# Attention scores as three fp32r passes over high and low parts of the rotated q and k, with the split on VectorE

## The chip, the cores and the metric

The kernel runs on one NeuronCore of a Trainium2 chip. The metric is the device time of one execution in microseconds (us); before the change its median over three runs is 1100.25 us (1099.61 to 1100.65). The engines are named as in the profile: PE is TensorE (PEld its weight loads), DVE is VectorE, ACT is ScalarE, POOL is GpSimd, SP is SyncE, which issues DMAs.

## The reference

The program is one transformer layer with adaptive normalisation on x of shape (4, 512, 512), fp32 throughout. The part that matters is the attention: 16 heads of 32 columns, q and k rotated in pairs of columns, a full softmax that is masked only afterwards.

```python
h = _layernorm(x, axis=-1) * (1 + ca) + sa
q = (h @ Wq + bq).reshape(Bsz, Tl, NH, HS).transpose(0, 2, 1, 3)
k = (h @ Wk + bk).reshape(Bsz, Tl, NH, HS).transpose(0, 2, 1, 3)
v = (h @ Wv + bv).reshape(Bsz, Tl, NH, HS).transpose(0, 2, 1, 3)
q, k = apply_rope(q), apply_rope(k)
attn = jnp.einsum('bhqd,bhkd->bhqk', q, k) * scale
attn = jax.nn.softmax(attn, axis=-1) * tril[None, None, :, :]
out = jnp.einsum('bhqk,bhkd->bhqd', attn, v)
x = x + ga * (out.transpose(0, 2, 1, 3).reshape(Bsz, Tl, h) @ Wo + bo)
```

A second normalisation and a feed-forward part with Hadamard transforms follow. They are not touched.

## The kernel before

There are three stages: attention, the output projection with the second normalisation, and the feed-forward part (FFN). Each engine has its own instruction list, written out by hand, with semaphores between the lists. Every engine works its list in order.

The attention stage goes over 16 values of m: four batches b times four groups g of four heads, m = 4b + g. A group of four heads fills the 128 partitions, 32 for each head, with q and k transposed (columns of the head on partitions, 512 positions along the free dimension). Each m has four rounds q = 0 to 3, one for each block of 128 query positions, so there are 64 rounds. A round, by engine:

- PE: `scores(m, q)` (line 397) makes four matmuls, one for each head, on four groups of 32 rows of the array, into four PSUM banks. It waits for all exponentials of the round before. Then come the transposes of the round before's probabilities (`probs_transposes`, line 421), a portion of a projection for a later m (`project`, line 348: three fp32r passes hi-hi, lo-hi, hi-lo), the sums over v (`sums`, line 412), and the transposes of the round's own first probabilities. In rounds listed in `NORM_AT` it also transposes a block of the next batch's normalised input.
- DVE: four reduces for the negated maximum (line 773), then what the round has beside them: at q = 0 the reciprocal of the sums (`inverse`) and for the next m's q the pair swap and the product with the sines (`rope_swap`, `rope_sin`, lines 678 and 682); at q = 2 the same for k; at q = 3 `normalize_output`; and in some rounds (g, q) of the first three batches the next batch's normalisation: `normalize` at (0,1), the split into high and low parts (`split_norm`, lines 668 and 670) once at (1,1) and at (1,3) and twice at (2,1), and statistics for the batch after that at (3,2) and (3,3) of the first two batches. `gates` runs once, at (2,0) of the last batch.
- ACT: evacuations of transposed probabilities (line 560) and of projections (`evac_qk`, line 529), four exponentials (line 582).
- POOL: four masks (line 852) for the round before, `rope_cos` (line 837) at even q and `rope_add` (line 843) at odd q for the next m, between the second and the third mask; then one or two butterflies of a Hadamard transform of the FFN's weights (`fly`, line 867) from (0,3) on in each batch, two at (1,1), (2,1) and (3,1).

Before the loop, DVE makes the low parts of the three weights (`split_lo`, line 641). The one for v stands behind the rotation of the first m's q and k, and PE's projection of v waits for it. PE's list then has that projection, a projection of q for m = 1, and the first scores.

The rotation before the change: `rope_cos` writes raw times cosines into `qk_rot` (two buffers, by m), the shuffle and the sines work in `qk_swap`, and `rope_add` adds `qk_swap` to `qk_rot` in place. The scores read `qk_rot` as fp32.

Of the kernel before, what the change touches and what calls it, by code (L numbers as in the profile page):

```python
# [20 lines left out]
F32 = mybir.dt.float32  # L21
F32R = mybir.dt.float32r
ALU = mybir.AluOpType
# [3 lines left out]
P = 128  # L27
B = 4
T = 512
H = 512  # L30
NT = T // P
KB = H // P
NH = 16
HS = H // NH
HG = P // HS
# [101 lines left out]
def stage_attention(nc, a, sem, bank, t):  # L137
# [7 lines left out]
    with ctx:  # L145
        def sb(name, shape, dt=F32):
            return ctx.enter_context(nc.sbuf_tensor(name, shape, dt))
# [3 lines left out]
        rope = [sb(f"rope_{n}", [P, T]) for n in ("cos", "sin")]  # L151
# [6 lines left out]
        ht = (t["pair_x"], [sb(f"ht_odd_{part}", [P, KB, T], F32R) for part in ("hi", "lo")])  # L158
        qk_raw = sb("qk_raw", [P, 2, T])
        qk_swap = sb("qk_swap", [P, 2, T])  # L160
        qk_rot = sb("qk_rot", [P, 2, 2, T])
        v_wide = sb("v_wide", [P, T])
        v_sb = sb("v_sb", [P, 2, NT, P])
        probs = sb("probs", [P, HG, T])
# [19 lines left out]

        names = ("w_loaded0 w_loaded1 w_loaded2 tables_loaded w_split_hi w_split_lo x_loaded stats_done aggr_done "
                 "vareps_done rstd_done normed pr_done pr_free turned turn_free ht_hi_done ht_split swapped "
                 "sin_done cos_done rotated sc_done neg_max_done "
                 "exp_done masked av_done vo_free inv_done wide_done attn_stored0 attn_stored1 "
                 "ot_loaded ot_hi_done ot_split wo_loaded wo_hi_done wo_split out_scale_loaded gate_chain gates_ready "
                 "gates_stored ident_loaded rows_loaded scale_rows_loaded mod_loaded had_loaded cols_psum cols_done silu_done c_zero "  # L190
# [2 lines left out]
        s = {n: sem("b_" + n) for n in names.split()}  # L193
# [30 lines left out]
        def pr_use(kind, m):  # L224

            return 3 * m + "qkv".index(kind)
# [104 lines left out]
        def _(pe):  # L331
# [56 lines left out]
            def scores(m, q):  # L388


                if m or q:
                    pe.wait_ge(s["exp_done"], m * U + q * HG)
                if q == 0:
                    pe.wait_ge(s["rotated"], 2 * m + 2)
                for h in range(HG):
                    hs = slice(h * HS, (h + 1) * HS)
                    ins = nc.tensor.matmul(s_bank[h][:], qk_rot[hs, m % 2, 0, q * P:(q + 1) * P], qk_rot[hs, m % 2, 1, :],  # L397
                                           start=True, stop=True)
                ins.then_inc(s["sc_done"], 1)

            def sums(m, pair):
# [236 lines left out]
        def _(dve):  # L638
            def split_lo(w):
                dve.wait_ge(s["w_split_hi"], w + 1)  # L640
                nc.vector.tensor_tensor(w_lo[w][:], w_raw[w], w_hi[w][:].bitcast(F32), ALU.subtract).then_inc(s["w_split_lo"], 1)
# [31 lines left out]
            def rope_swap(m, which):  # L673
                waits = [(s["pr_free"], pr_use("qk"[which], m) + 1)]
                if m:
                    waits.append((s["rotated"], 2 * (m - 1) + which + 1))
                wait_apart(dve, s["dve_passed"], *waits)
                nc.vector.stream_shuffle(qk_swap[:, which, :], qk_raw[:, which, :], swap_pairs).then_inc(s["swapped"], 1)

            def rope_sin(m, which):  # L680
                dve.wait_ge(s["swapped"], 2 * m + which + 1)
                nc.vector.tensor_tensor(qk_swap[:, which, :], qk_swap[:, which, :], rope[1][:],
                                        ALU.mult).then_inc(s["sin_done"], 1)

            def inverse(m):

# [65 lines left out]
            rope_sin(0, 0)  # L752
            rope_swap(0, 1)
            rope_sin(0, 1)
            split_lo(2)

            dve.wait_ge(s["had_loaded"], 16)
# [7 lines left out]
            for m in range(M):  # L765
                b, g = divmod(m, G)
                ahead = b < B - 1
                for q in range(NT):
# [5 lines left out]
                                                negate=True).then_inc(s["neg_max_done"], 1)  # L774
                    if q == 0 and m:
                        inverse(m - 1)
                    if q == 3 and m:
                        normalize_output(m - 1)
                    if q == 0 and m < M - 1:
# [41 lines left out]
        def _(pool):  # L821
# [9 lines left out]
                nc.gpsimd.tensor_tensor(rstd[:], var_eps[:], t["neg_half"][:], ALU.pow).then_inc(s["rstd_done"], 1)  # L831

            def rope_cos(m, which):
                pool.wait_ge(s["pr_free"], pr_use("qk"[which], m) + 1)
                if m >= 2:
                    pool.wait_ge(s["sc_done"], (m - 1) * NT)
                nc.gpsimd.tensor_tensor(qk_rot[:, m % 2, which, :], qk_raw[:, which, :], rope[0][:],
                                        ALU.mult).then_inc(s["cos_done"], 1)

            def rope_add(m, which):  # L840
                pool.wait_ge(s["sin_done"], 2 * m + which + 1)
                pool.wait_ge(s["cos_done"], 2 * m + which + 1)
                nc.gpsimd.tensor_tensor(qk_rot[:, m % 2, which, :], qk_rot[:, m % 2, which, :], qk_swap[:, which, :],
                                        ALU.add).then_inc(s["rotated"], 1)

            def mask(uu):
# [30 lines left out]
            for m in range(M):  # L877
                b, g = divmod(m, G)
                for q in range(NT):
                    u0 = m * U + q * HG  # L880
                    if u0:
                        mask(u0 - 4)
                        mask(u0 - 3)
                    if m < M - 1:
                        (rope_cos, rope_add)[q % 2](m + 1, q // 2)
                    if u0:
                        mask(u0 - 2)
                        mask(u0 - 1)
                    if m == 0 and q == 0:
                        power(1)  # L890
                    if b < B - 2 and (g, q) == (3, 3):
                        power(b + 2)
                    if (g, q) in FLY_AT:
                        for i in FLY_AT[g, q]:
                            fly(b, i)
# [709 lines left out]
```

## Time and profile before

| | |
|---|---|
| median of three runs | 1100.25 us (1099.61 to 1100.65) |
| the profiled execution | 1099.73 us, span 1097.3 us |
| mean granted clock of PE | 0.971 of full speed |
| busy share of the span | PE 93%, PEld 69%, DVE 57%, ACT 43%, POOL 28% |
| chain that ended last, by line | 1433 32%, 1451 15% (FFN matmuls) |

The span is what the profiler saw of one execution; the time is a little longer. The attention stage lies between about 44 us (first scores) and 420 us, the FFN after 538 us. A busy PE is not PE at its peak, because matmuls are pipelined and their ends are modelled. In a line of the timeline the first two numbers are start and duration in us; "x4" means four instructions of the kind merged into one piece; a bracket gives the idle time ahead of it and whose work ended that.

### The profile page before, as it was taken

To read this page: it belongs to the slowest core of one execution; us is meant where nothing else is said; L and a number is where in the kernel's file an instruction comes from. 1 tells how busy PE (TensorE), PEld (TensorE's weight loads), DVE (VectorE), ACT (ScalarE), POOL (GpSimd) and SP (SyncE) were. 2 spreads that over 40 slices of the span, in tenths; PEclk is the share of its full clock that TensorE was granted. 3 is DMA by queue.
4 is the path that set the end of the run, shared out by engine and by line. 5 is a ranking of instruction groups with operands and counts; after the bars stand their busy time and mean duration, and the time that the engine had idled before them with its cause. 6 is when DMAs were issued, how large, how long until landed. Compare 5 with 4: busy or idle time off the path is not lost.

```text
span 1097.3 us, 15515 instructions
## 1 busy us (share of the span) xinstructions
PE 1017.8 (93%) x5637; PEld 760.8 (69%) x5637; DVE 626.0 (57%) x1042; ACT 473.7 (43%) x1089; POOL 311.3 (28%) x421
## 2 busy tenths in 40 slices
PE   4699999999999887996699999999999999999997
PEld 2466666666666544773488888888888888888886
DVE  4667777886776754465334444344444444444588
ACT  3389889888988784556211111111111111111100
POOL 1457757766765652562400000000000000000000
PEclk9889999999999987998799999999999999999999
DMA  7201132120121003631320010100101001000042
GB/s 285 85 1 49 49 112 73 50 87 11 59 93 44 11 11 131 234 134 40 109 83 20 1 39 20 39 20 1 39 20 38 21 1 39 20 1 1 9 162 78
DMA packets 29635, 63.57 MB, mean 58 GB/s; under 512 B 1836, under 2 KB 6256, under 8 KB 28024
## 3 DMA queue, kind: packets, MB, share of 16 engines
q1 hardware_dynamic: 26744, 56.27, 14.6%
q10 hardware_dynamic: 2688, 6.29, 1.5%
q8 instruction: 45, 0.74, 0.3%
q14 instruction: 30, 0.25, 0.1%
q0 software_dynamic: 128, 0.03, 0.0%
HBM read 45.80 MB, written 16.79 MB: 57 GB/s over the span
## 4 chain that ended last, share of the span: by engine, by line
PE 49%; DVE 1%; issue 0%; DVEq 0%
PE bank L1433 32%; PE bank L1451 15%; PE bank L906 1%; PE bank L914 1%; PE bank L911 1%; DVE last_y L1550 1%; DVE acc L1554 0%; DVE acc L1536 0%; DVE act_f L1506 0%; DVE acc L1539 0%; DVE pair_x_hi L1512 0%; DVEq L1553 0%; DVE pair_x_lo L1514 0%; DVEq L1494 0%; DVEq L1504 0%
## 5 line engine op out<-in xcount | busy, mean ns | idle before, releaser
L773 DVE TENSOR_REDUCE neg_max<-bank 128x1 f32<-128x512 f32 x256 | 158.9, 683 | 95.5 <-PE bank L397 95.5
L1484 ACT ACTIVATE act_f<-bank,ffn_scale 128x512 f32<-128x512 f32 x64 | 44.1, 689 | 324.3 <-PE bank L1433 324.3
L582 ACT ACTIVATE probs<-bank,neg_max 128x512 f32<-128x512 f32 x256 | 174.6, 697 | 11.3 <-DVE neg_max L773 10.9
L1506 DVE SCALAR_TENSOR_TENSOR act_f<-bank,ffn_scale,act_f 128x512 f32<-128x512 f32 x64 | 48.1, 751 | 227.6 <-PE bank L1433 227.6
L421 PEld LDWEIGHTS bank<-ident,probs 128*128 128x128 f32 x640 | 78.0, 146 | 78.0 <-issue 55.4
L560 ACT ACTIVATE probs_t<-bank 128x128 f32<-128x128 f32 (+3 forms) x256 | 106.3, 443 | 38.8 <-PE bank L421 36.9
L421 PE MATMUL bank<-ident,probs 128*128 128x128 f32 x640 | 110.7, 289 | 9.7 <-ACT probs_t L560 7.1
L852 POOL TENSOR_SCALAR_AFFINE_SELECT probs_t<-probs_t 128x128 f32<-128x128 f32 x256 | 84.9, 338 | 119.6 <-ACT probs_t L560 118.5
L1525 DVE TENSOR_TENSOR acc<-bank,acc 128x512 f32<-128x512 f32 x112 | 77.3, 690 | 53.8 <-PE bank L1451 53.7
L1451 PE MATMUL bank<-wdn_hi,pair_x_hi 128*128 128x512 f32 x256 | 103.0, 402 | 2.2 <-DVE last_y L1550 2.2
L1433 PE MATMUL bank<-h_hi,wug_hi 128*128 128x512 f32 x256 | 101.1, 395 | 1.8 <-DVEq L1494 1.8
L1433 PE MATMUL bank<-h_hi,wug_lo 128*128 128x512 f32 x256 | 100.5, 392 | 0.0
L1433 PE MATMUL bank<-h_lo,wug_hi 128*128 128x512 f32 x256 | 100.4, 392 | 0.0
L1433 PE MATMUL bank<-h_hi,pair_w_hi 128*128 128x512 f32 x256 | 100.1, 391 | 0.0
L1451 PE MATMUL bank<-wdn_lo,pair_x_hi 128*128 128x512 f32 x256 | 100.1, 391 | 0.0
L1451 PE MATMUL bank<-wdn_hi,pair_x_lo 128*128 128x512 f32 x256 | 99.8, 390 | 0.0
L1433 PE MATMUL bank<-h_hi,pair_w_lo 128*128 128x512 f32 x256 | 99.7, 390 | 0.0
L1433 PE MATMUL bank<-h_lo,pair_w_hi 128*128 128x512 f32 x256 | 99.6, 389 | 0.0
L397 PE MATMUL bank<-qk_rot 32*128 32x512 f32 x512 | 76.4, 668 | 15.0 <-ACT probs L582 14.7
L867 POOL TENSOR_TENSOR wdn<-wdn 128x512 f32<-128x512 f32 x64 | 88.9, 1394 | 0.3
L1451 PEld LDWEIGHTS bank<-wdn_hi,pair_x_hi 128*128 128x128 f32 x256 | 48.1, 188 | 13.5 <-DVE last_y L1550 3.8
L1433 PEld LDWEIGHTS bank<-h_hi,wug_hi 128*128 128x128 f32 x256 | 48.5, 189 | 12.1 <-DVEq L1494 2.2
(203 smaller groups left out, 1825.0 us busy)
## 6 DMA issues: line engine op xcount, KB each, us to landing
wdn<-in_L_ffn_W_down SPq DMA_DIRECT2D x4, 1024.0 KB, 5.1
tile_b<-in_L_wmod SPq DMA_DIRECT2D x4, 1024.0 KB, 5.5
attn_d<-attn_out SPq DMA_DIRECT2D x16, 256.0 KB, 2.1
wd_d<-wdn SPq DMA_DIRECT2D x4, 1024.0 KB, 3.8
xs<-in_L_attn_x SPq DMA_DIRECT2D x4, 1024.0 KB, 6.6
x_d<-xs SPq DMA_DIRECT2D x16, 256.0 KB, 3.2
raw_dn<-wd_d SPq DMA_DIRECT2D x8, 512.0 KB, 3.2
raw_ug<-in_L_ffn_W_up SPq DMA_DIRECT2D x8, 512.0 KB, 3.7
```

The lines of the kernel that those rows point to most:

```text
L397: ins = nc.tensor.matmul(s_bank[h][:], qk_rot[hs, m % 2, 0, q * P:(q + 1) * P], qk_rot[hs, m % 2, 1, :], start=True, stop=True)
L421: ins = nc.tensor.transpose(out[:, j * P:(j + 1) * P], probs[:, uu % HG, j * P:(j + 1) * P], t["ident"][:])
L560: nc.scalar.activation(probs_t[q // 2][:, h, 0:q + 1, q % 2 * P:(q % 2 + 1) * P], turn_bank[TURN["probs", uu] % 2][:, 0:(q + 1) * P].rearr ...
L582: nc.scalar.activation(probs[:, u % HG, :], s_bank[u % HG][:], ACT.Exp, bias=neg_max[:, m % 2, u:u + 1], accum_out=row_sum[:, m % 2, u:u + ...
L773: nc.vector.tensor_reduce(neg_max[:, m % 2, u:u + 1], s_bank[h][:], AX.X, ALU.max, negate=True).then_inc(s["neg_max_done"], 1)
L852: nc.gpsimd.affine_select(out=v, in_=v, compare_op=ALU.is_ge, fill=0.0, base=0, pattern=[[1, P]], channel_multiplier=-1).then_inc(s["maske ...
L867: nc.gpsimd.tensor_tensor(w[:, ms, op, ns], v[:, ms, 0, ns], v[:, ms, 1, ns], (ALU.add, ALU.subtract)[op]).then_inc(s["butterfly"], 1)
L1433: ins = nc.tensor.matmul(bk[ib % 2][:], w[:, which, kb, ib * P:(ib + 1) * P], h[:, kb, b * T:(b + 1) * T], start=kb == 0 and n == 0, stop= ...
L1451: ins = nc.tensor.matmul(y_bank[tt % 2][:], x[:, half, ib, ts], w[:, ib, :], start=ib == 0 and n == 0, stop=ib == EB - 1 and n == 2)
L1484: nc.scalar.activation(act_f[:, ib % 2, :], g_bank[ib % 2][:], ACT.Silu, scale=fs[:, 1, e * EB + ib:e * EB + ib + 1]).then_inc(s["silu_don ...
L1506: nc.vector.scalar_tensor_tensor(out=f, in0=u_bank[ib % 2][:], scalar=fs[:, 0, e * EB + ib:e * EB + ib + 1], in1=f, op0=ALU.mult, op1=ALU. ...
L1525: nc.vector.tensor_tensor(acc[:, at, :], y_bank[tt % 2][:], acc[:, at, :], ALU.add).then_inc(s["acc_done"], 1)
```

## The change

`qk_rot` is replaced by two pairs of buffers, `qk_hi` and `qk_lo`, in fp32r. The scores become three passes over the four heads: high with high, high with low, low with high parts, twelve matmuls for four. The rotation now works in place: `rope_cos` multiplies `qk_raw` by the cosines where it lies, after the shuffle has read it, and `rope_add` leaves the sum in `qk_swap`. A new function `split_qk` on DVE casts the sum to the high part and subtracts it to get the low part. It stands twice ahead of the loop (before the low part of v's weight) and in each round of odd q, behind the reduces. In POOL's list `rope_cos` moves behind the four masks; `rope_add` stays between the second and the third.

```diff
-        qk_rot = sb("qk_rot", [P, 2, 2, T])
+        qk_hi, qk_lo = (sb(f"qk_{part}", [P, 2, 2, T], F32R) for part in ("hi", "lo"))
...
                 if q == 0:
-                    pe.wait_ge(s["rotated"], 2 * m + 2)
-                for h in range(HG):
-                    hs = slice(h * HS, (h + 1) * HS)
-                    ins = nc.tensor.matmul(s_bank[h][:], qk_rot[hs, m % 2, 0, q * P:(q + 1) * P], qk_rot[hs, m % 2, 1, :],
-                                           start=True, stop=True)
+                    pe.wait_ge(s["qk_split"], 2 * m + 2)
+                for i, (qp, kp) in enumerate(((qk_hi, qk_hi), (qk_hi, qk_lo), (qk_lo, qk_hi))):
+                    for h in range(HG):
+                        hs = slice(h * HS, (h + 1) * HS)
+                        ins = nc.tensor.matmul(s_bank[h][:], qp[hs, m % 2, 0, q * P:(q + 1) * P], kp[hs, m % 2, 1, :],
+                                               start=i == 0, stop=i == 2)
...
             def rope_swap(m, which):
-                    waits.append((s["rotated"], 2 * (m - 1) + which + 1))
+                    waits.append((s["qk_split"], 2 * (m - 1) + which + 1))
...
+            def split_qk(m, which):
+                dve.wait_ge(s["rotated"], 2 * m + which + 1)
+                if m >= 2:
+                    dve.wait_ge(s["sc_done"], (m - 1) * NT)
+                hi = qk_hi[:, m % 2, which, :]
+                nc.vector.tensor_copy(hi, qk_swap[:, which, :]).then_inc(s["qk_hi_done"], 1)
+                dve.wait_ge(s["qk_hi_done"], 2 * m + which + 1)
+                nc.vector.tensor_tensor(qk_lo[:, m % 2, which, :], qk_swap[:, which, :], hi.bitcast(F32),
+                                        ALU.subtract).then_inc(s["qk_split"], 1)
...
             rope_sin(0, 1)
+            split_qk(0, 0)
+            split_qk(0, 1)
             split_lo(2)
...
                     if q == 0 and m:
                         inverse(m - 1)
+                    if q % 2 == 1 and m < M - 1:
+                        split_qk(m + 1, q // 2)
                     if q == 3 and m:
                         normalize_output(m - 1)
...
             def rope_cos(m, which):
-                pool.wait_ge(s["pr_free"], pr_use("qk"[which], m) + 1)
-                if m >= 2:
-                    pool.wait_ge(s["sc_done"], (m - 1) * NT)
-                nc.gpsimd.tensor_tensor(qk_rot[:, m % 2, which, :], qk_raw[:, which, :], rope[0][:],
+                pool.wait_ge(s["swapped"], 2 * m + which + 1)
+                nc.gpsimd.tensor_tensor(qk_raw[:, which, :], qk_raw[:, which, :], rope[0][:],
                                         ALU.mult).then_inc(s["cos_done"], 1)
...
-                nc.gpsimd.tensor_tensor(qk_rot[:, m % 2, which, :], qk_rot[:, m % 2, which, :], qk_swap[:, which, :],
+                nc.gpsimd.tensor_tensor(qk_swap[:, which, :], qk_raw[:, which, :], qk_swap[:, which, :],
                                         ALU.add).then_inc(s["rotated"], 1)
...
-                    if m < M - 1:
-                        (rope_cos, rope_add)[q % 2](m + 1, q // 2)
+                    if m < M - 1 and q % 2 == 1:
+                        rope_add(m + 1, q // 2)
                     if u0:
                         mask(u0 - 2)
                         mask(u0 - 1)
+                    if m < M - 1 and q % 2 == 0:
+                        rope_cos(m + 1, q // 2)
```

## Rows read from the trace of the kernel before

**Rows 1.** The chain that ended last, in order of time (start, us, what).
```profile
563.87 5.44 PE bank L1433 x24
```

**Rows 2.** Busy time of each engine in one stretch of the attention stage.
```profile
core 0: us, PE busy (x) PEld busy (x) DVE busy (x) ACT busy (x) POOL busy (x), PEclk, DMA share, GB/s
...
215.00:300.00 85.00, 81.78 (x628) 54.21 (x629) 66.70 (x114) 75.11 (x203) 59.54 (x91) 1.00 0.13 48
```

**Rows 3.** Waits of the whole span (total us, times, longest).
```profile
DVE neg_max L773 <- PE bank L397: 95.5, 53, 7.6
```

**Rows 4.** Timeline of PE and its weight loads, scores of one round, (3,0).
```profile
209.48 0.31 PEld L397 LDWEIGHTS bank<-qk_rot 32*128 32x128 f32 x8 [0.17 <-issue]
209.49 0.71 PE L397 MATMUL bank<-qk_rot 32*128 32x512 f32 x4
...
210.02 0.61 PE L397 MATMUL bank<-qk_rot 32*128 32x512 f32 x4
210.56 0.66 PE L421 MATMUL bank<-ident,probs 128*128 128x128 f32 x4
```

**Rows 5.** Timeline of ACT, evacuation ahead of the first exponential, (2,0) and (3,0).
```profile
187.82 1.09 ACT L560 ACTIVATE probs_t<-bank 128x512 f32<-128x512 f32 x2
...
211.25 0.60 ACT L560 ACTIVATE probs_t<-bank 128x512 f32<-128x512 f32 x1 [0.43 <-PE bank L421]
```

**Rows 6.** Timeline of DVE, round (2,1) and the start of (2,2); statistics at (3,3).
```profile
193.58 2.48 DVE L773 TENSOR_REDUCE neg_max<-bank 128x1 f32<-128x512 f32 x4 [1.52 <-PE bank L397]
195.99 0.42 DVE L668 CAST pair_x_hi<-ht_f 128x512 fp32r<-128x512 f32 x1
196.44 0.69 DVE L670 TENSOR_TENSOR pair_x_lo<-ht_f,pair_x_hi 128x512 fp32r<-128x512 f32 x1
197.05 1.50 DVE L668 CAST pair_x_hi<-ht_f 128x512 fp32r<-128x512 f32 x1
198.58 1.64 DVE L670 TENSOR_TENSOR pair_x_lo<-ht_f,pair_x_hi 128x512 fp32r<-128x512 f32 x1
200.14 2.47 DVE L773 TENSOR_REDUCE neg_max<-bank 128x1 f32<-128x512 f32 x4
...
230.37 1.86 DVE L646 BATCH_NORM_STATS2 stats<-tile_a 128x6 f32<-128x512 f32 x3
```

**Rows 7.** Timeline of POOL, rounds (2,0) and (2,1).
```profile
191.41 1.78 POOL L867 TENSOR_TENSOR wdn<-wdn 128x512 f32<-128x512 f32 x1
...
196.52 3.14 POOL L867 TENSOR_TENSOR wdn<-wdn 128x512 f32<-128x512 f32 x2
```

**Rows 8.** Timeline of DVE, POOL and PE ahead of the loop.
```profile
34.31 2.28 DVE L641 TENSOR_TENSOR wv_lo<-probs_t,wv_hi 128x2048 fp32r<-128x2048 f32 x1
...
34.47 3.26 POOL L843 TENSOR_TENSOR qk_rot<-qk_rot,qk_swap 128x512 f32<-128x512 f32 x1 [0.62 <-DVE qk_swap L682]
...
36.64 0.80 PE L348 MATMUL bank<-pair_x_hi,wv_hi 128*128 128x512 f32 x1 [4.87 <-DVE wv_lo L641]
```

**Rows 9.** Timeline of PE, scores of (2,1) to (2,3), and round (2,1) of batch 3.
```profile
192.37 1.14 PE L397 MATMUL bank<-qk_rot 32*128 32x512 f32 x8
...
197.80 1.14 PE L397 MATMUL bank<-qk_rot 32*128 32x512 f32 x8 [0.21 <-ACT probs L582]
...
203.97 1.14 PE L397 MATMUL bank<-qk_rot 32*128 32x512 f32 x8 [0.73 <-ACT probs L582]
...
374.97 1.14 PE L397 MATMUL bank<-qk_rot 32*128 32x512 f32 x8 [0.41 <-ACT probs L582]
...
382.36 0.73 PE L376 MATMUL bank<-ident,inv_wide 128*128 128x128 f32 x4 [3.09 <-ACT probs_t L560]
...
384.09 2.09 PE L397 MATMUL bank<-qk_rot 32*128 32x512 f32 x8 [0.58 <-ACT probs L582]
...
391.96 1.12 PE L397 MATMUL bank<-qk_rot 32*128 32x512 f32 x5
```

**Rows 10.** Busy time of each engine and granted clock after that round.
```profile
382.00:389.00 7.00, 6.07 (x24) 3.73 (x25) 3.07 (x7) 5.50 (x17) 4.66 (x7) 0.55 0.01 2
```

**Rows 11.** Timeline of DVE, the reduces of that round.
```profile
379.87 2.48 DVE L773 TENSOR_REDUCE neg_max<-bank 128x1 f32<-128x512 f32 x4
```

More of the change, by code:

```diff
@@ L186, in stage_attention @@
                  "vareps_done rstd_done normed pr_done pr_free turned turn_free ht_hi_done ht_split swapped "
-                 "sin_done cos_done rotated sc_done neg_max_done "
+                 "sin_done cos_done rotated qk_hi_done qk_split sc_done neg_max_done "
                  "exp_done masked av_done vo_free inv_done wide_done attn_stored0 attn_stored1 "
```

## The prediction

> **What bounds the kernel now.** The page comes first: TensorE is busy 93% of the span. Then the chain that ended last: after 538 us it is one unbroken line of FFN matmuls in lots of 24 [rows 1], which the change does not touch; only the attention stage, 44 to 420 us, can move. Then a stretch of that stage: of 85 us TensorE is busy 81.8, ScalarE 75.1, VectorE 66.7 [rows 2], so no engine has much room. Last the waits and the order of time: VectorE waits for the scores [rows 3], ScalarE for the transposes that follow the scores [rows 5], the scores for the last exponential. It is one loop per round (one m and one q, 64 rounds): scores, transposes of the round before, four reduces on VectorE, four exponentials on ScalarE, scores. Whatever is cut between a round's scores and its first exponential shortens the round; whatever makes the reduces late lengthens it. Below, T is the start of a round's scores and (g,q) its place in a batch.
>
> **The scores.** [Rows 4] show one round. The eight weight loads take 0.31 us, four matmuls start at 209.49, the second four at 210.02, and the transposes at 210.56: 1.07 us. Each half is two passes over 512 columns on four row groups at once: the first half lasts 0.10 us longer (0.71 to 0.61), the filling with weights; so two passes are 0.53 - 0.10 = 0.43, and 0.54 - 0.43 = 0.11 is the way out. An fp32r pass on the whole array steps by 5.44 / 24 = 0.23 us [rows 1]. Three of them on row groups: 0.10 + 3 x 0.23 + 0.11 = 0.90, a saving of 0.17 a round. Bounds: 0.23 if the third set of loads hides better than I assume, 0.02 if every pass pays its filling of 0.10. I take 0.17, as loads are seen to run under matmuls: all eight are done by 209.79, the first matmuls run to 210.20.
> The Trainium skill, "TensorE: Matmul & The Clock Gate", Part 3, speaks against that: weight loads overlap running matmuls only where the row group differs. By it each pass would show its loads and the saving would be about 0.02 us. The trace disagrees as far as it goes, since the second four loads are of the same four row groups.
>
> Where does 0.17 us count? In (3,0) ScalarE waits 0.43 us for the transposes behind the scores; in (2,0) it comes to the same evacuation later, without a wait [rows 5], because an extra evacuation stands ahead of it. So in (1,0), (1,3) and (2,0) of the first three batches, 9 rounds, nothing is gained, and in 55 it is: **-9.4 us** (-12.6 to -1.1).
>
> **VectorE gets 32 splits.** The same two operations exist for the normalised input: a cast of 0.42 and a subtraction of 0.69 us, 1.11 together, when nothing else runs [rows 6]. But in that same round the next pair took 1.50 and 1.64, while two GpSimd butterflies of about 1.2 us took 3.14 together [rows 7]. The ends fit one reading: a VectorE operation on SBUF and a GpSimd operation wait for each other whole, and take turns. So a split costs 1.11 plus each GpSimd operation that gets between. It also waits for GpSimd's `rope_add`, and the reduces of the next round queue behind it on VectorE.
>
> **Start.** Today wv_lo runs on VectorE directly after the second `rope_sin`, and TensorE waits 4.87 us for it [rows 8]; the first scores stand behind that projection and the next. Both first splits now stand ahead of wv_lo. In turns from the end of the second sin at about 34.1 us on: cos to 35.3, cast 35.6, add 36.8 (it took 3.26 because it waited for wv_lo; 1.2 alone), subtraction 37.4, second split 38.5, wv_lo 40.8 instead of 36.59: **+4.2** (2.2 for the bare splits; 5.8 with a clock that rises later).
>
> **Rounds in which VectorE is full.** Reduces start 1.21 after T today and take 2.48 [rows 6, 9]; with the shorter scores they start at T+1.04 and end at about T+3.5. Those of the next round should start at T+6.3 (a round of 5.43, less 0.17, plus 1.04). What lies between must fit 2.8 us.
> (2,1): now `rope_cos`, which has to wait for the shuffle, stands between the last mask and the butterfly of the round before; that butterfly ended at T+0.8 (193.19) [rows 7] and will end at T+2.0; two masks (0.54) and the add (1.25): T+3.8. Only then may the split start. In turns: mask 0.29, cast 0.3, mask 0.27, subtraction 0.6: T+5.2. Then the two old splits of the norm against two butterflies and the next masks: 1.2, 0.3, 1.2, 0.6 (T+8.5), 0.3, 0.3, 0.25, 0.6: T+9.9. The reduces are 3.6 late. Today they are 1.13 late there (200.14 against 197.80 + 1.21), and that round takes 6.17 after one of 5.43 [rows 6, 9]: lateness comes through less about 0.4. So 3.2 - 0.7 = 2.5, three times: **+7.5** (3.3 to 10.5).
> (1,1): the same turns with one norm split less: T+8.5, 2.2 late, 1.85 lost where nothing is today, three times: **+5.6** (0, if VectorE runs 3.5 + 2 x 1.11 undisturbed, to 7).
> (0,1): split 1.3 and the four-part normalisation 1.9: T+6.7, **+0.9** for three (0 to 1.5).
> (3,3), first two batches: the butterfly of (3,2) ends near T+2.5, add T+4.3, split T+5.75, output 0.65, and three statistics of 1.86 us [rows 6], 2.4 with their sums: T+8.9. The scores of the next m need the split and start 0.45 late, the reduces 1.75: **+4.4** (1.6 to 5).
> At four other joints (a butterfly ahead of the add, no later start of the scores) the scores wait some 0.3 us for the split: **+1.2** (0 to 4).
> In the other odd rounds the split ends by T+5.9 and is hidden behind the wait for the next scores; without that cover each would cost 1 us. Even rounds gain room: sin, released together with cos, now goes first and takes the bare 0.69, and the masks no longer stand behind cos. No DMA changes; a butterfly that ends 1.2 us later only delays a store of the stage.
>
> **Sum.** Losses 4.2 + 7.5 + 5.6 + 0.9 + 4.4 + 1.2 = 23.8; gain 9.4; +14.4. The profiled execution took 1099.73 us, 0.5 under the median of 1100.25; it gives 1114.1. I forecast **1114**.
>
> **Rivals.**
> Clock: at 378 us today five small VectorE operations make the reduces 3.7 us late (379.87 against 374.97 + 1.21 [rows 9, 11]). TensorE then waits 3.09 us, the granted clock is 0.55 of full over the next 7 us (mostly the lower of its two levels, 1.2 and 2.4 GHz), the round takes 9.12 instead of 5.43, and the next 7.87 [rows 9, 10]. That next round pays 2.4 us. If (2,2) after the change stalls like that, up to 3 x 2.4 and a slower start: 1114 + 5 to 12 = 1119 to 1126. For it: my 3.6 us of lateness is about the same; against it: those rounds still have a projection to run, which keeps TensorE busy longer.
> Faster: the turns between VectorE and GpSimd hardly bite, because the splits in (1,1) and (2,1) are through before the butterflies start. It needs the add to end by T+3.5 and the butterflies to wait. The losses are then at their lower bounds, 2.2 + 3.3 + 1.6 = 7.1; with a gain of 9.4 to 12.6 the time is 1094 to 1098. It decides once the losses are under 9.4. Against it: butterflies come right behind the masks, and today the same splits of the norm are already caught by them.
> No change: losses about 9 to 10, gain 9.4: 1098 to 1102.
> Loads seen in each pass: the gain falls to about 1 us, 1114 + 8 = 1122. It would also be so by the skill's rule above; [rows 4] bear against it.
> The change doesn't do what it says: if the twelve matmuls ran one after another, 12 x 0.23 = 2.76 instead of 1.07, 64 times, +108: 1208. [Rows 4] show row groups running together in fp32, and nothing says fp32r differs.
>
> **How the numbers follow.** Chances: forecast 0.60, clock 0.12, loads seen 0.05, one after another 0.02, no change 0.09, faster 0.12. About 0.2% (2.2 us) is what a measurement of this kernel can tell from no change. So slower 0.79, same 0.09, faster 0.12. All costs at their low ends give 1094, at their high ends 1132, with the clock 1139; the range from 1100 to 1127 leaves out the faster case, part of "no change" and the serial one. The forecast's own range is 1104 to 1124.
>
> **What the changed profile would show.** Scores of twelve matmuls lasting about 0.90 us with the first reduce near T+1.04; a TensorE wait for wv_lo near 9 us; casts and subtractions of the split well above 0.42 and 0.69 on average; sin near 0.69; the reduces of (2,2) some 4.6 us after their scores and those of (1,2) some 3.2; VectorE's total wait for scores well under 95.5 us. I am wrong if the rounds after (1,1) and (2,1) start their reduces on time, if wv_lo moves by less than 2 us, or if the scores take over 1.05 us.

## The result

The changed kernel takes 1114.57 us (median of four runs, 1112.82 to 1114.77) against 1099.93 for the kernel before on the same chip (1099.59 to 1100.65): ratio 1.0128, 95% interval 1.0114 to 1.0142. The profiled execution of the changed kernel is the quickest of the four, 1112.82 us, span 1110.9, mean granted clock 0.962.

The page and its groups of instructions first (busy us, share, count; in a group busy us and mean ns, then idle time ahead of it and what ended it):

```profile
PE 1017.2 (92%) x5893; PEld 778.8 (70%) x5893; DVE 661.3 (60%) x1106; ACT 473.7 (43%) x1089; POOL 328.1 (30%) x421
...
L788 DVE TENSOR_REDUCE neg_max<-bank 128x1 f32<-128x512 f32 x256 | 158.7, 682 | 60.2 <-PE bank L398 60.2
...
L852 POOL TENSOR_TENSOR qk_raw<-qk_raw,rope_cos 128x512 f32<-128x512 f32 x32 | 56.4, 1762 | 42.2 <-DVE qk_swap L679 41.8
```

VectorE has 661 us of work instead of 626 and waits 60.2 us for the scores, where it was 95.5 [rows 3]. `rope_cos` takes 1.76 us on average: it now waits behind the sines.

The timeline of PE in the second batch, scores of (2,1), (2,2) and (2,3), and the scores of (3,0) with what follows them; then PE's weight loads in (3,0):

```profile
200.53 0.50 PE L398 MATMUL bank<-qk_hi 32*128 32x512 f32 x4
...
205.77 0.51 PE L398 MATMUL bank<-qk_hi 32*128 32x512 f32 x4 [0.19 <-ACT probs L583]
...
214.13 0.51 PE L398 MATMUL bank<-qk_hi 32*128 32x512 f32 x4 [0.73 <-ACT probs L583]
...
219.70 0.50 PE L398 MATMUL bank<-qk_hi 32*128 32x512 f32 x4
220.00 0.43 PE L398 MATMUL bank<-qk_lo,qk_hi 32*128 32x512 f32 x4
220.23 0.43 PE L398 MATMUL bank<-qk_hi,qk_lo 32*128 32x512 f32 x4
220.59 0.66 PE L422 MATMUL bank<-ident,probs 128*128 128x128 f32 x4
```

```profile
219.78 0.22 PEld L398 LDWEIGHTS bank<-qk_lo,qk_hi 32*128 32x128 f32 x4
220.01 0.22 PEld L398 LDWEIGHTS bank<-qk_hi,qk_lo 32*128 32x128 f32 x4
```

The twelve score matmuls take 220.59 - 219.70 = 0.89 us here, and 0.90 in the median of the 64 rounds, for 1.07 [rows 4]. The passes follow each other after 0.30 and 0.23 us. The weights of the second and third pass are loaded from 219.78 and 220.01 on, while the pass before them still runs on the same row groups, so their loads cost no time. But the round from (2,2) to (2,3) takes 214.13 - 205.77 = 8.36 us, for 6.17 [rows 9].

Why, shows the timeline of VectorE in (2,1), and of GpSimd beside it, which answer to [rows 6, 7]:

```profile
201.55 2.48 DVE L788 TENSOR_REDUCE neg_max<-bank 128x1 f32<-128x512 f32 x4 [0.85 <-PE bank L398]
204.87 0.49 DVE L693 CAST qk_hi<-qk_swap 128x512 fp32r<-128x512 f32 x1 [0.83 <-POOL qk_swap L858]
205.39 0.69 DVE L695 TENSOR_TENSOR qk_lo<-qk_swap,qk_hi 128x512 fp32r<-128x512 f32 x1
206.00 1.52 DVE L669 CAST pair_x_hi<-ht_f 128x512 fp32r<-128x512 f32 x1
207.56 1.66 DVE L671 TENSOR_TENSOR pair_x_lo<-ht_f,pair_x_hi 128x512 fp32r<-128x512 f32 x1
209.14 0.51 DVE L669 CAST pair_x_hi<-ht_f 128x512 fp32r<-128x512 f32 x1
209.68 0.69 DVE L671 TENSOR_TENSOR pair_x_lo<-ht_f,pair_x_hi 128x512 fp32r<-128x512 f32 x1
210.29 2.48 DVE L788 TENSOR_REDUCE neg_max<-bank 128x1 f32<-128x512 f32 x4
```

```profile
201.81 1.29 POOL L882 TENSOR_TENSOR wdn<-wdn 128x512 f32<-128x512 f32 x1
...
203.55 1.28 POOL L858 TENSOR_TENSOR qk_swap<-qk_raw,qk_swap 128x512 f32<-128x512 f32 x1
...
205.48 3.19 POOL L882 TENSOR_TENSOR wdn<-wdn 128x512 f32<-128x512 f32 x2
```

The split waits for the add (`rope_add`), which stands behind a late butterfly; then the norm's cast and subtraction, 0.42 and 0.69 us alone, run beside two butterflies and take 1.52 and 1.66, while the two butterflies take 3.19 for about 2.5. The reduces of (2,2) start 210.29 - 205.77 = 4.52 us after their scores; 1.02 is on time.

In the two traces the last scores start 13.9 us later than before. Where these are lost is read by taking, for each round, the distance from its scores to the next ones, in both traces. After minus before: first scores +3.4; (1,2) in three batches +3.6 (5.43 to 6.61 each); (2,2) in three +6.6; (2,3) in two of three +4.7 (a lower clock, below); (0,0) after a statistics round, twice, +1.6; from (2,1) to (3,2) of the last batch +0.8; all other rounds together -6.9. The FFN starts 13.3 us later and takes as long as before, within 0.4 us.

### The profile page after: what moved, and what is told of

It reads as the page before. It is cut to its first block, busy times and chain, and to the rows that moved or that the text cites. A ratio compares the mean times of both kernels' runs of the same rounds, so it can differ in the third digit from the quotient of the medians.

```text
span 1110.9 us, 16091 instructions
## 1 busy us (share of the span) xinstructions
PE 1017.2 (92%) x5893; PEld 778.8 (70%) x5893; DVE 661.3 (60%) x1106; ACT 473.7 (43%) x1089; POOL 328.1 (30%) x421
## 4 chain that ended last, share of the span: by engine, by line
PE 49%; DVE 1%; issue 0%; DVEq 0%
PE bank L1450 32%; PE bank L1468 15%; PE bank L923 1%; PE bank L931 1%; PE bank L928 1%; DVE last_y L1567 0%; DVE acc L1571 0%; DVE acc L1553 0%; DVE act_f L1523 0%; DVE acc L1556 0%; DVE pair_x_hi L1529 0%; DVEq L1570 0%; DVE pair_x_lo L1531 0%; DVEq L1511 0%; DVEq L1521 0%
## 5 line engine op out<-in xcount | busy, mean ns | idle before, releaser
L788 DVE TENSOR_REDUCE neg_max<-bank 128x1 f32<-128x512 f32 x256 | 158.7, 682 | 60.2 <-PE bank L398 60.2
L422 PE MATMUL bank<-ident,probs 128*128 128x128 f32 x640 | 113.5, 293 | 17.7 <-ACT probs_t L561 10.9
L882 POOL TENSOR_TENSOR wdn<-wdn 128x512 f32<-128x512 f32 x64 | 92.8, 1455 | 0.3
L852 POOL TENSOR_TENSOR qk_raw<-qk_raw,rope_cos 128x512 f32<-128x512 f32 x32 | 56.4, 1762 | 42.2 <-DVE qk_swap L679 41.8
L1468 PEld LDWEIGHTS bank<-wdn_hi,pair_x_hi 128*128 128x128 f32 x256 | 48.1, 188 | 13.8 <-DVE last_y L1567 3.8
```

Of the source, the lines that this page charges most:

```text
L422: ins = nc.tensor.transpose(out[:, j * P:(j + 1) * P], probs[:, uu % HG, j * P:(j + 1) * P], t["ident"][:])
L788: nc.vector.tensor_reduce(neg_max[:, m % 2, u:u + 1], s_bank[h][:], AX.X, ALU.max, negate=True).then_inc(s["neg_max_done"], 1)
L852: nc.gpsimd.tensor_tensor(qk_raw[:, which, :], qk_raw[:, which, :], rope[0][:], ALU.mult).then_inc(s["cos_done"], 1)
L882: nc.gpsimd.tensor_tensor(w[:, ms, op, ns], v[:, ms, 0, ns], v[:, ms, 1, ns], (ALU.add, ALU.subtract)[op]).then_inc(s["butterfly"], 1)
L1468: ins = nc.tensor.matmul(y_bank[tt % 2][:], x[:, half, ib, ts], w[:, ib, :], start=ib == 0 and n == 0, stop=ib == EB - 1 and n == 2)
```

## The experiments

The kernel before was timed beside each group of runs and took 1099.8 to 1100.9 us in the median; the ratios are to that. Differences from the changed kernel are differences of the medians.

### The passes without the splits

The kernel before with three fp32r passes over one rounded copy of the rotated q and k; the low parts are left out, so nothing is added to VectorE.

```diff
-        qk_rot = sb("qk_rot", [P, 2, 2, T])
+        qk_rot = sb("qk_rot", [P, 2, 2, T], F32R)
...
-                for h in range(HG):
+                for i in range(3):
+                  for h in range(HG):
...
-                                           start=True, stop=True)
+                                           start=i == 0, stop=i == 2)
...
```

> The kernel before with only the scores changed: three fp32r passes, all on one rounded copy of the rotated q and k that GpSimd writes; no split on VectorE, no low parts (left out of the sum), rotation as before. If a round gains about 0.18 us wherever it stands, as the changed kernel's rounds (1,0) and (2,0) suggest (6.14 for 6.31), 64 rounds give -11.5 us, about 1088.5. If only the 55 rounds of the prediction gain, -9.4, about 1090.5. If the passes on row groups bring nothing by themselves, 1100.

Measured: 1091.81 us (1091.51 to 1093.04), ratio 0.993 (0.9912 to 0.9949), 8.0 us under before. By rounds: 0.16 to 0.19 us in most, (1,0) and (2,0) among them, which the prediction had left out; 0.12 to 0.14 in (1,2), (0,2) and (3,2); 0.07 in (3,3); nothing in (1,3), (2,2) and (2,3). In (2,2) the reduces are late by VectorE's own list (2.36 us after their scores here): scores that start sooner only wait longer. The profiled execution, the slowest of the four, shows 6.1 us of it at the last scores; in (3,0) of its last batch it lost 1.0 at a granted clock of 0.74. So the passes are worth some 8 us, less than either expectation.

### The splits without the passes

The changed kernel, but with four fp32 matmuls over the high part; the low part is made and not used.

```diff
-                for i, (qp, kp) in enumerate(((qk_hi, qk_hi), (qk_hi, qk_lo), (qk_lo, qk_hi))):
...
+                    ins = nc.tensor.matmul(s_bank[h][:], qk_hi[hs, m % 2, 0, q * P:(q + 1) * P].bitcast(F32),
+                                           qk_hi[hs, m % 2, 1, :].bitcast(F32), start=True, stop=True)
```

> The changed kernel with fp32 scores again (four matmuls, over the high part alone; the low parts are made but left out of the scores). It keeps all splits, waits and orders. If gain and loss of the change simply add, this costs 14.6 + 11.5 = 26 us over the kernel before, about 1126. If the loss hangs on the shorter scores (a longer round gives VectorE 0.18 us more room), less: 1118 to 1122.

Measured: 1116.71 us, ratio 1.0153 (1.013 to 1.0177): +16.9, under both expectations. The two halves, -8.0 and +16.9, make +8.9; together they cost +14.6. The missing 5.7 has two sources in the traces. In this kernel no round (2,3) runs at a lower clock; in the changed one two do, +2.3 each, 4.7 together. And in (1,2) and (2,2) the loss is 0.95 and 1.74 here, but 1.2 and 2.2 with the shorter scores, 2.5 more in six rounds than the two halves add up to. VectorE sets those rounds, and the split ahead of them does not come sooner when the scores do: in (1,1) it ends at T+4.97 here and at T+4.99 in the changed kernel, in (2,1) at T+5.3 and T+5.6, while the next scores come 0.19 us sooner there. The last batch gives some 1 us of it back.

### The low part of v's weight first

```diff
+            split_lo(2)
             split_qk(0, 0)
             split_qk(0, 1)
-            split_lo(2)
```

> The changed kernel with the low part of v's weight made ahead of the first two splits. By the theory the projection of v starts some 3.5 us earlier and so does everything after it: 3.4 us faster than the changed kernel, about 1111. Rival: the first scores then wait for the splits instead, and 0 to 1 us is gained.

What the changed kernel does ahead of the loop, VectorE and the projection of v that waits, answering to [rows 8]:

```profile
33.93 1.49 DVE L693 CAST qk_hi<-qk_swap 128x512 fp32r<-128x512 f32 x1
35.45 1.64 DVE L695 TENSOR_TENSOR qk_lo<-qk_swap,qk_hi 128x512 fp32r<-128x512 f32 x1
37.01 0.41 DVE L693 CAST qk_hi<-qk_swap 128x512 fp32r<-128x512 f32 x1
37.46 0.69 DVE L695 TENSOR_TENSOR qk_lo<-qk_swap,qk_hi 128x512 fp32r<-128x512 f32 x1
38.07 2.28 DVE L642 TENSOR_TENSOR wv_lo<-probs_t,wv_hi 128x2048 fp32r<-128x2048 f32 x1
...
40.41 0.80 PE L348 MATMUL bank<-pair_x_hi,wv_hi 128*128 128x512 f32 x1 [8.74 <-DVE wv_lo L642]
```

The first split runs in turns with cos and add (1.49, 1.64), the second alone (0.41, 0.69). With the order turned round: 1109.27 us (1105.59 to 1112.56), ratio 1.0089 (1.006 to 1.0118), 5.3 less than the changed kernel. The first scores start at 44.69 instead of 47.95, which is 3.3 of it. The other 2 us are not shown to come from the order: the four runs spread over 7 us, and in the profiled one, the quickest, the stretches at the lower clock behind (2,2) cost 2.3 us less than in the changed kernel.

### Thin butterflies in four rounds

The six butterflies of (1,0), (1,1), (2,0) and (2,1) work on one column each; the rest of their work is left out.

```diff
...
+                if thin:
+                    ms, ns = slice(ms.start, ms.start + 1), slice(ns.start, ns.start + 1)
...
-                            fly(b, i)
+                            fly(b, i, g in (1, 2) and q < 2)
```

> The changed kernel with the six butterflies of rounds (1,0), (1,1), (2,0), (2,1) cut to single columns (most of those six of sixteen pieces of the Hadamard transform is left out); VectorE's list is untouched. If the turns with GpSimd make the reduces late, those of (1,2) are on time again and those of (2,2) late by 0.5 to 1.2 us instead of 3.5, the clock stays up, and the kernel is 13 to 18 us faster than the changed one, 1097 to 1101. If VectorE's own operations are too many for the round, under 4 us faster, over 1110.

Measured: 1093.14 us, ratio 0.9945 (0.9928 to 0.9963), 21.4 less than the changed kernel, more than the 13 to 18 expected: the reduces of (2,2) are only 0.35 to 0.43 us late, and the round of the gates in the last batch gained too (9.11 for 10.20). Its VectorE in (2,1):

```profile
193.85 2.48 DVE L788 TENSOR_REDUCE neg_max<-bank 128x1 f32<-128x512 f32 x4 [1.24 <-PE bank L398]
196.25 0.42 DVE L693 CAST qk_hi<-qk_swap 128x512 fp32r<-128x512 f32 x1
196.70 0.69 DVE L695 TENSOR_TENSOR qk_lo<-qk_swap,qk_hi 128x512 fp32r<-128x512 f32 x1
197.31 0.42 DVE L669 CAST pair_x_hi<-ht_f 128x512 fp32r<-128x512 f32 x1
...
199.44 0.68 DVE L788 TENSOR_REDUCE neg_max<-bank 128x1 f32<-128x512 f32 x1
```

The same operations, each at its bare 0.42 or 0.69, and no wait for the add: three splits fit between the reduces. Round (1,2) takes 5.3 and (2,2) 5.2 us, better than before the change (6.17), and no (2,3) runs at the lower clock. That VectorE simply had too many operations, the rival, is out: they are all there. It is the butterflies beside and ahead of them.

### The butterflies ahead of the last two masks

All work is done. In every round the butterflies run between the second and the third mask, which wait for exponentials anyway, instead of behind the fourth; the doubled ones move to (1,2), (2,2) and (3,2).

```diff
-        FLY_TWICE = ((1, 1), (2, 1), (3, 1))
+        FLY_TWICE = ((1, 2), (2, 2), (3, 2))
...
                         rope_add(m + 1, q // 2)
+                    if (g, q) in FLY_AT:
+                        for i in FLY_AT[g, q]:
+                            fly(b, i)
                     if u0:
                         mask(u0 - 2)
                         mask(u0 - 1)
...
-                    if (g, q) in FLY_AT:
-                        for i in FLY_AT[g, q]:
-                            fly(b, i)
```

> The changed kernel, complete, with GpSimd's list reordered: the butterflies stand between the second and the third mask (behind the add in odd rounds), where VectorE works on its reduces, and the double ones move from (1,1), (2,1), (3,1) to (1,2), (2,2), (3,2). VectorE's list is untouched. If the turns with GpSimd cost the time, the splits run close to their bare 1.11 us, the reduces of (1,2) start near T+1.02 and those of (2,2) near T+1.4 to 2.0, and the time is 1093 to 1098. If the work is only moved and other waits take its place (later masks, a later add), over 1106.

Measured: 1103.71 us, ratio 1.004 (1.0027 to 1.0052): 11 less than the changed kernel, but not the 1093 to 1098 expected. (1,2) is on time (5.3) and (2,2) takes 6.3 to 6.5 with its reduces at T+2.5 to 2.7, later than expected, and (0,3), (1,3) and (3,3) grew by 0.3 to 0.4. There, VectorE, GpSimd and PE at (0,3) of the second batch:

```profile
163.86 1.50 DVE L693 CAST qk_hi<-qk_swap 128x512 fp32r<-128x512 f32 x1 [0.22 <-POOL qk_swap L858]
165.39 0.69 DVE L695 TENSOR_TENSOR qk_lo<-qk_swap,qk_hi 128x512 fp32r<-128x512 f32 x1
...
163.79 1.29 POOL L882 TENSOR_TENSOR wdn<-wdn 128x512 f32<-128x512 f32 x1
...
166.23 0.51 PE L398 MATMUL bank<-qk_hi 32*128 32x512 f32 x4 [0.32 <-DVE qk_lo L695]
```

The butterfly starts right behind the add, ahead of the cast that was waiting for the same add: the cast takes 1.50 us for 0.49, and the next m's scores now wait 0.32 for the low part. The prediction had priced such a wait at four joints of the changed kernel, from a butterfly ahead of the add. There it doesn't occur: behind the add stand two masks, and the cast gets through (0.49).

### Room made elsewhere too, and the gates spread

Two versions more, on top of the last: first the low part of v's weight ahead of the splits, the second norm split of (2,1) moved into (2,2), and the statistics spread over (3,1) to (3,3); then also the five operations of `gates`, which stood together at (2,0) of the last batch, spread over (1,1), (2,1) and (2,3).

```diff
...
                     if ahead and (g, q) == (2, 1):
                         split_norm(b + 1, 2)
-                        split_norm(b + 1, 3)
...
+                    if ahead and (g, q) == (2, 2):
+                        split_norm(b + 1, 3)
...
-                    if not ahead and (g, q) == (2, 0):
-                        gates()
+                    if not ahead and (g, q) in ((1, 1), (2, 1), (2, 3)):
+                        gates({(1, 1): (0, 1), (2, 1): (2, 3), (2, 3): (4,)}[g, q])
...
```

> As the run with early butterflies, and with the low part of v's weight first, the last split of the norm in (2,2) ahead of the swap instead of in (2,1), and the statistics spread over (3,1) to (3,3). By the theory 3.3 us less at the start, 1 us less at each of two (0,0) rounds, up to 1 us less at each (2,2): 1087 to 1091. Rival: the moved pieces make other rounds late, no faster than 1093.

> As the run with room made, and the five small operations of the gates in the last batch spread over (1,1), (2,1) and (2,3) instead of all in (2,0). The round (2,1) of the last batch then takes about 5.3 instead of 9.1 to 10.2 us, and the half clock after it is gone: 4 to 6 us less, 1082 to 1087. Rival: the clock falls later in the stage anyway, and 3 us or less are gained.

Measured: 1103.24 us, ratio 1.0029 (1.0018 to 1.004), and 1095.94, ratio 0.9969 (0.9958 to 0.998); both forecasts were too low. One of the first version's twelve executions took 5544 us at the full clock, for a reason that is not known. In the first version the rival came true, that the moved pieces make other rounds late. Moving the norm split was a mistake: (2,2) came down to 5.2, but (2,3) went up to 7.2, 12.4 for the two instead of 11.9: the moved split meets a butterfly ahead of the pair swap, so cos, add and the split of k all come later, and the next m's scores wait for them. The gates were the larger thing. In the changed kernel they run behind the reduces of (2,0) of the last batch; VectorE, then GpSimd:

```profile
388.03 1.40 DVE L727 TENSOR_SCALAR ht_f<-mod_acc 4x512 f32<-4x512 f32 x1
389.35 1.77 DVE L728 SCALAR_TENSOR_TENSOR ht_f<-mod_acc 4x512 f32<-4x512 f32 x1
391.15 0.42 DVE L731 TENSOR_SCALAR ht_f<-ht_f 4x512 f32<-4x512 f32 x1
391.61 0.69 DVE L733 SCALAR_TENSOR_TENSOR ht_f<-ht_f 4x512 f32<-4x512 f32 x1
392.33 1.64 DVE L737 SCALAR_TENSOR_TENSOR ht_f<-ht_f,out_scale 4x512 f32<-4x512 f32 x1
```

```profile
389.10 1.46 POOL L882 TENSOR_TENSOR wdn<-wdn 128x512 f32<-128x512 f32 x1
...
391.70 1.72 POOL L858 TENSOR_TENSOR qk_swap<-qk_raw,qk_swap 128x512 f32<-128x512 f32 x1
```

These are operations on four partitions. Three of them take 1.40, 1.77 and 1.64 us beside GpSimd's cos, butterfly and add, where in the kernel before, at other moments, the same three took 0.42, 0.77 and 0.69. The reduces behind them start 6 us after their scores. Spread, the round takes 5.24 us instead of 10.20. In part the rival held here too: the lower clock now comes later, and (3,0) and (3,1) of the last batch take 7.20 and 7.25 us.

### The same room in the kernel before

The kernel before with the same moves of the norm split, the statistics, the gates and the butterflies.

```diff
...
                         (rope_cos, rope_add)[q % 2](m + 1, q // 2)
+                    if (g, q) in FLY_AT:
+                        for i in FLY_AT[g, q]:
+                            fly(b, i)
                     if u0:
                         mask(u0 - 2)
...
```

> The kernel before (fp32 scores, no splits) with the same moves: butterflies early, norm split and statistics spread, gates spread. If the moves help by what they take from VectorE's late rounds, 0.8 us at three (2,2) rounds and 4 to 6 at the gates: 1091 to 1096. The difference to the changed kernel with the same moves is then what the three passes are worth once VectorE has room: about 8 us by the run with the passes alone. If the moves are worth as much here as there, the passes are worth nothing.

Measured: 1094.55 us (1092.97 to 1097.59), ratio 0.9959 (0.9945 to 0.9973). So with these moves the change brought nothing: 1095.94 with it, 1094.55 without.

### Early butterflies, but not in the rounds that end an m

The lesson of the last five: early butterflies only at q = 0, 1 and 2; both norm splits back in (2,1); everything else as in the last version. Once with the change, once in the kernel before (with the same edit), timed beside each other in five rounds.

```diff
...
                         rope_add(m + 1, q // 2)
+                    if q < 3 and (g, q) in FLY_AT:
+                        for i in FLY_AT[g, q]:
+                            fly(b, i)
                     if u0:
                         mask(u0 - 2)
                         mask(u0 - 1)
...
-                    if (g, q) in FLY_AT:
+                    if q == 3 and (g, q) in FLY_AT:
...
```

> The changed kernel with wv's low part first, the butterflies ahead of the last two masks in the rounds q = 0 to 2 alone (in q = 3 they stay behind all masks, so behind the split of k that the next head group's scores wait for), the doubled butterflies in (1,2), (2,2), (3,2), the statistics and the gate's operations spread, and both norm splits left in (2,1). Turn-taking theory (a VectorE operation on SBUF that runs beside a butterfly costs about a butterfly more, and a late split is a loss only where something waits for it): (0,3) back from 6.10 to 5.7 us, (1,3) from 6.1 to 5.8, (3,3) from 5.88 to 5.5, (2,2) and (2,3) together 11.8 instead of 12.4, which is 6 to 7 us under the version with all butterflies early: 1088 to 1091, ratio 0.989 to 0.993. Rival (the extra time of those rounds is VectorE's and ScalarE's own work, whoever runs beside it): the q = 3 rounds keep 6.1 and 5.88, and it stays at 1094 to 1096.

> The same moves made in the kernel before (four fp32 matmuls for the scores, no split). Turn-taking theory: its q = 3 rounds had no loss to win back (5.86 and 5.55 us in both earlier versions of it), so only (2,2) with (2,3) gains, about 0.7 in three batches: 1092 to 1093, ratio 0.993 to 0.994. The changed kernel with room would then be 2 to 4 us quicker than the old scores with room. Rival (the passes gain nothing once rooms are made): both come out within 1 us of each other.

Measured with the change: 1088.5 us (1085.17 to 1090.31), ratio 0.9888 (0.9871 to 0.9906), as the theory of turns had it. (0,3) is back at 5.70, (1,3) at 5.87, (3,3) at 5.48; (2,2) with (2,3) takes 11.9. VectorE and GpSimd in its (2,1):

```profile
192.71 1.35 DVE L693 CAST qk_hi<-qk_swap 128x512 fp32r<-128x512 f32 x1
194.09 0.69 DVE L695 TENSOR_TENSOR qk_lo<-qk_swap,qk_hi 128x512 fp32r<-128x512 f32 x1
194.71 0.52 DVE L669 CAST pair_x_hi<-ht_f 128x512 fp32r<-128x512 f32 x1
195.25 0.69 DVE L671 TENSOR_TENSOR pair_x_lo<-ht_f,pair_x_hi 128x512 fp32r<-128x512 f32 x1
...
197.02 2.48 DVE L794 TENSOR_REDUCE neg_max<-bank 128x1 f32<-128x512 f32 x4
```

```profile
192.50 1.28 POOL L890 TENSOR_TENSOR wdn<-wdn 128x512 f32<-128x512 f32 x1
193.73 1.21 POOL L875 TENSOR_SCALAR_AFFINE_SELECT probs_t<-probs_t 128x128 f32<-128x128 f32 x2
...
197.23 2.53 POOL L890 TENSOR_TENSOR wdn<-wdn 128x512 f32<-128x512 f32 x2
```

One butterfly is met (1.35); the doubled ones run beside reduces, which read the score banks in PSUM, and both keep their bare times (2.48 for four, 2.53 for two).

Measured without the change: 1089.9 us (1089.45 to 1092.2), ratio 0.9909 (0.9894 to 0.9925), better than expected: its (2,2) with (2,3) came down by 1.3 a batch instead of 0.7. The lead of the three passes is 1.4 us in the medians, with intervals that overlap, so their gain over the old scores is not separated by these runs. In the two traces, from (1,0) of the first batch to (2,0) of the last, where both run at the full clock, it is 292.0 us to 295.5: the 52 rounds gain 3.4 us, some 3 less than they could, because (2,2) still takes 6.3 to 6.5 for 5.3. Both versions beat the kernel before by about 1%, and most of that has nothing to do with the scores: of the 11 us in the version without the change, the trace shows 6.2 in the two rounds around the gates and 2.6 in the three (2,2).

## Why the prediction was right, and where it wasn't

The time, 1114 for 1114.57, and the mechanism in the main were right: shorter scores whose gain is less than what late reduces cost, because VectorE and GpSimd take turns in SBUF. Not every term was right, and one rival came true in part. Predicted from the sum's own terms, each net of the 0.17 where the prediction had a gain, against measured round by round:

| | predicted | measured |
|---|---|---|
| first scores later | +4.2 | +3.4 |
| (2,2), three batches | +7.0 | +6.6 |
| (1,2), three batches | +5.0 | +3.6 |
| (0,0) after statistics, two | +4.1 | +1.6 |
| (2,3), three batches: clock | -0.5 | +4.7 |
| (2,1) to (3,2), last batch | -1.0 | +0.8 |
| all others | -4.4 | -6.9 |
| sum | +14.4 | +13.9 (rounded terms: 13.8) |

- **The scores**: 0.90 us and the first reduce at T+1.02, predicted 0.90 and T+1.04. The prediction set the Trainium skill's rule against [rows 4] ("TensorE: Matmul & The Clock Gate", Part 3: weight loads overlap running matmuls only on other row groups). This trace decides for [rows 4]: the loads of the second and third pass run under the pass before on the same row groups, and the third pass follows the second after 0.23 us.
- **The list of rounds without a gain failed.** It took ScalarE's missing bracket in (2,0) [rows 5] as a sign that nothing waits there. (1,0) and (2,0) gained 0.16 to 0.18 without the splits; of its three only (1,3) gained nothing. The others without a gain were (2,2) and (2,3), and in part (3,3). Over all rounds it is 8.0 us, for 9.4. The piece ahead of that evacuation was this:

```profile
187.00 0.69 ACT L529 ACTIVATE qk_raw<-bank,cols 128x512 f32<-128x512 f32 x1
```

  It ends at 187.69 and the evacuation starts at 187.82 [rows 5]. There is a gap of 0.13 us after all, too short for the timeline to give it a bracket, so a bracket that is missing proves little.
- **(2,1)**: split until T+5.5 (predicted 5.2), reduces 3.5 late (3.6), loss 6.6 (7.0). Nearly as worked out, partly because two misses cancel: the add ended at T+4.3, not T+3.8, and the split took 1.25 us behind it, not 1.46. The experiment with thin butterflies shows the cause.
- **(1,1), (3,3) and (0,1) were priced too high**. At (1,1) and (3,3) the split was taken at about 1.46 us, in turns with two masks. Masks of 128 x 128 hardly hold VectorE up: cast and subtraction took 0.49 and 0.69 beside them, 1.25 behind the add with their gaps. In (1,2) the reduces came 1.8 late (predicted 2.2). In (3,3) the add also ended at T+3.8, not T+4.3; the split was done in time for the next scores and the reduces were 1.6 late, so the loss was 1.0 a round, not 2.2. After (0,1) they were 0.18 late, at no cost; the 0.4 that the prediction had there was worth nothing by its own rule that lateness comes through less 0.4.
- **The four joints** cost nothing. The experiment with early butterflies brought such a wait about, through a butterfly behind the add.
- **The start**: wv_lo ended at 40.35 (predicted 40.8), the scores moved by 3.4 (4.2). The experiment with the order turned round gives 3.3 back.
- **The clock** stood among the rivals, with 0.12, and came in two batches of three; the forecast should have held a part of it. Busy time and granted clock (the column PEclk) of (2,2) and (2,3) in the first and in the second batch:

```profile
core 0: us, PE busy (x) PEld busy (x) DVE busy (x) ACT busy (x) POOL busy (x), PEclk, DMA share, GB/s
109.05:117.42 8.37, 6.00 (x37) 4.08 (x37) 8.27 (x12) 5.07 (x15) 5.59 (x7) 0.92 0.00 0
117.42:125.28 7.86, 7.86 (x39) 5.96 (x40) 4.29 (x8) 5.28 (x14) 6.11 (x8) 0.65 0.13 41
205.77:214.13 8.36, 5.70 (x38) 3.89 (x38) 8.26 (x12) 5.07 (x15) 5.59 (x7) 1.00 0.01 2
214.13:219.70 5.57, 5.57 (x39) 4.23 (x40) 3.85 (x8) 5.21 (x14) 5.57 (x8) 1.00 0.00 0
```

  The stall is the same to 0.01 us, 8.37 and 8.36; after the first TensorE runs at 0.65 of full, mostly at 1.2 GHz, and the next round takes 7.86, after the second at 2.4 GHz and 5.57.
- **The gates** were left at today's cost. They meet cos, a butterfly and the add, which come at other moments now: the round takes 10.2 us for 9.12 [rows 9].

So the losses that were worked out came to some 16 us instead of 24 (3.4 at the start, 4.0 and 6.6 after (1,1) and (2,1), 2.0 after (3,3), each without the scores' gain), and clock and gates, which the sum did not hold, brought 5 to 6 back. That the total fits within a microsecond is partly chance: a sum that was 8 us too high in its losses and 1.4 too high in its gain met 5 to 6 us that it had left out.

What stays open is why the clock fell after two of three nearly equal stalls. With the low part of v's weight first it fell after (2,2) of the second and third batch, for a shorter stretch ((2,3) takes 6.7 us there, not 7.9), and not in the first; with the splits alone, where TensorE stalls 0.4 us less a round, in none. No run tells what decides it.

## What to carry to other kernels

A cut on the engine at the head of a loop is worth its time only in rounds where nothing else is late; run the cut without its cost and the cost without the cut, and don't expect the two to add up (here -8.0 and +16.9 gave +14.6). Before work is moved to VectorE, look at what GpSimd runs at that moment: here an operation on SBUF cost its bare time plus each two-input GpSimd operation that it met, so the order of GpSimd's list decided. Spreading five small operations and moving GpSimd's work beside operations that read PSUM made more here (11 us, without the change) than the three passes alone (8). What a step that feeds the next iteration waits for should not be followed at once by other work on the partner engine: in (0,3) that made a cast of 0.49 us 1.50.

## What the runs showed of the hardware

- A cast or subtraction on SBUF and a GpSimd addition that meet are served whole, one after the other, in turns: 0.42 becomes 1.52 and 0.69 becomes 1.66 beside butterflies of about 1.27, and two butterflies take 3.19. That holds for operations on four partitions too (1.40 to 1.77). The Trainium skill has the rule ("SBUF — State Buffer", section "SBUF: two separate sides"): a VectorE operation in a mode that uses both ports, or with two inputs in SBUF, and a GpSimd operation lock the port pair that they share for a whole instruction, and the other engine waits. The trace agrees, with 1.52 and 1.66. Masks cost VectorE little (0.49 to 0.52 for 0.42 beside them) and wait themselves: two take 1.21 beside a split and 0.54 alone. Reduces from PSUM and butterflies leave each other alone (2.48 for four reduces, with or without butterflies).
- Twelve fp32r matmuls in three passes on four row groups take 0.90 us, four fp32 ones 1.07. The weight loads of a pass stay hidden under the pass before on the same row groups (loads from 219.78 and 220.01, passes at 219.70, 220.00 and 220.23).
- Nearly the same stall of TensorE, rounds of 8.37 and 8.36 us, was followed by the lower clock once (granted 0.65) and not the other time (1.00) within one execution; the lower clock cost 2.3 us.
